# A relational graph layer: the tensor engine's announcements moved from the last matmul to a drain

### What is the reference?

```python
h = relu(layernorm(x))                      # x: 12500 nodes x 64, float32
W = einsum("rb,bio->rio", comp, basis)      # 64 relations, each 64 x 64
msg = h[src] * edge_weight                  # 200000 edges, sorted by dst
s = segment_sum(msg, etype * N + dst, R * N).reshape(R, N, 64)
g = relu(einsum("rni,rio->no", s, W) + bias)
y = g + relu(h @ res_w.T + res_b)
out = x + batchnorm(y) * gamma + beta       # mean and variance over the nodes
```

### What does the change do?

The last matmul of a product, of a unit and of a head group no longer raises the semaphore. A `drain` of TensorE behind it does.

```diff
--- before.py
+++ after.py
@@ -1291,7 +1291,8 @@
                     e.wait_ge(s_xo, ch + 1)
                     e.wait_ge(s_p2, X0 + ch + 1)
                 three_parts(b, lambda px, pw: xp[:, ch, px, n0:n0 + P],
-                            lambda px, pw: wp[:, pw, c * CLS:(c + 1) * CLS, :].rearrange("p r f -> p (r f)")).then_inc(s_pz, 1)
+                            lambda px, pw: wp[:, pw, c * CLS:(c + 1) * CLS, :].rearrange("p r f -> p (r f)"))
+                e.drain().then_inc(s_pz, 1)
 
             def residual(c):
                 b = bank(("r", c))
@@ -1415,7 +1416,7 @@
                         last = e.matmul(unit_psum(u)[h:h + F, 0:w], lhsT=rows, rhs=oh[:, t % NOH, 0:w],
                                         start=(k < 2), stop=(k >= size - 2))
                         if k == size - 1:
-                            last.then_inc(s_agg, 1)
+                            e.drain().then_inc(s_agg, 1)
                         if t in epi_after:
                             n = epi_after.index(t)
                             if n in done_from:
@@ -1433,7 +1434,7 @@
                         last = e.matmul(head_psum(t), lhsT=ab[:, t % NABS, :, :].rearrange("p a f -> p (a f)"),
                                         rhs=hoh[:, t % NHOH, 0:w], start=True, stop=True)
                         if head_last[t]:
-                            last.then_inc(s_hagg, 1)
+                            e.drain().then_inc(s_hagg, 1)
                     elif kind == "relations":
                         if r[0] == 0:
                             e.wait_ge(s_wf, 16)
```

### What did one profiled run look like?

How to read it: one execution, slowest core, us unless ns; L and a number is a source line. 1 busy time by engine, 2 the same in 40 slices (tenths; PEclk the granted TensorE clock), 3 DMA queues, 4 the chain that set the end, 5 groups by cost and what they waited for, 6 DMA issues and landing times. The chain is left out here.

```text
span 2561.0 us, 29441 instructions
## 1 busy us (share of the span) xinstructions
PE 1644.7 (64%) x6521; PEld 821.3 (32%) x6571; DVE 1041.8 (41%) x3400; ACT 1002.3 (39%) x2898; POOL 1476.7 (58%) x1567
## 2 busy tenths in 40 slices
PE   1257777777777777466576767577767697862423
PEld 1223223223323232244344334334333343331212
DVE  0422223233333321455565456536456373622323
ACT  0245543333333332756565445436355252500001
POOL 7254555545555454366666666666666666666663
PEclk9987788888887886555555655575665657575656
DMA  8157777777877774111111111111111111111111
GB/s 141 30 200 272 273 278 291 275 272 298 296 280 276 267 299 153 47 44 43 40 41 41 37 31 43 38 28 43 32 34 44 23 43 28 35 24 40 40 40 62
DMA packets 148577, 308.68 MB, mean 121 GB/s; under 512 B 52012, under 2 KB 52295, under 8 KB 148078
## 3 DMA queue, kind: packets, MB, share of 16 engines
q1 hardware_dynamic: 84242, 233.16, 23.9%
q0 software_dynamic: 49568, 50.86, 10.7%
q10 hardware_dynamic: 14588, 22.76, 3.2%
HBM read 80.28 MB, written 226.35 MB: 120 GB/s over the span
## 5 line engine op out<-in xcount | busy, mean ns | idle before, releaser
L642 POOL DMA_INDIRECT shared<-z_table,idx_all x1021 | 970.5, 951 | 595.4 <-issue 283.8
L614 POOL DMA_INDIRECT acc<-in_x,idx_all x520 | 493.2, 948 | 451.3 <-DMA head_rows<-acc 300.5
L788 ACT ACTIVATE res<-res,hw 128x64 f32<-128x64 f32 x1056 | 357.0, 426 | 212.6 <-issue 129.4
L1283 PE MATMUL zps<-wp,res 128*128 128x512 bf16 x1361 | 364.1, 412 | 107.2 <-issue 64.6
L1144 DVE TENSOR_SCALAR shared<-iota,rel_all,wgt_all 128x36 f32<-128x36 f32 (+9 forms) x1035 | 309.3, 332 | 302.3 <-remote 179.4
L1433 PE MATMUL mps<-wp,res 128*128 128x160 f32 (+4 forms) x432 | 212.3, 598 | 144.6 <-issue 76.9
L679 ACT ACTIVATE zst<-zps 128x512 f32<-128x512 f32 (+1 forms) x332 | 191.2, 605 | 261.0 <-PE zps L1283 113.4
L1433 PE MATMUL zps<-wp,res 128*128 128x160 f32 (+4 forms) x414 | 209.4, 610 | 108.6 <-issue 75.8
L1153 DVE TENSOR_SCALAR wp<-iota,rel_all,wgt_all 128x160 f32<-128x160 f32 (+4 forms) x528 | 211.5, 402 | 137.2 <-remote 78.7
L1283 PEld LDWEIGHTS zps<-wp,res 128*128 128x128 bf16 x1395 | 137.6, 104 | 314.2 <-issue 123.4
L1283 PE MATMUL mps<-wp,res 128*128 128x512 bf16 x628 | 182.8, 424 | 86.0 <-issue 41.3
(11 more groups left out here) (225 smaller groups left out, 1440.5 us busy)
## 6 DMA issues: line engine op xcount, KB each, us to landing
z_table<-zst SPq DMA_DIRECT2D x388, 512.0 KB
wp<-z_table SPq DMA_DIRECT2D x1536, 0.2 KB
head_rows<-acc SPq DMA_DIRECT2D x66, 256.0 KB
res<-head_rows ACTq DMA_DIRECT2D x64, 256.0 KB
shared<-z_table,idx_all POOLq DMA_INDIRECT x1021
acc<-in_x,idx_all POOLq DMA_INDIRECT x520
wp<-z_table ACTq DMA_DIRECT2D x256, 0.2 KB
zst<-in_x ACTq DMA_DIRECT2D x12, 256.0 KB
```

The lines of the kernel that those rows point to most:

```text
L614: e.indirect_dma_start(out=ring[:, b % NRING, i, :], out_offset=None, in_=x, in_offset=bass.IndirectOffsetOnAxis(ap=idx_first[:, t:t + 1] ...
L642: e.indirect_dma_start(out=ys[:, q % NY, :], out_offset=None, in_=table[:, :], in_offset=bass.IndirectOffsetOnAxis(ap=idx_all[:, col:col + ...
L788: last = e.activation(ab[:, t % NABS, a, :], hs[:, n % 2, i, :], ACT.Relu, scale=hw[:, n % 2, 0, i, a:a + 1], bias=hw[:, n % 2, 1, i, a:a ...
L1283: last = e.matmul(to, lhsT=stationary(px, pw), rhs=moving(px, pw), start=(a == 0), stop=(a == 2))
```

### How long did it take before?

| what | value |
|---|---|
| median of three runs | 2536.53 us (2534.69 to 2537.45) |
| the profiled execution's own time | 2563.02 us |
| its span | 2561.0 us |
| PE (TensorE matmul) busy | 1644.7 us, 64% |
| POOL (GpSimd) busy | 1476.7 us, 58% |
| DVE (VectorE) busy | 1041.8 us, 41% |
| ACT (ScalarE) busy | 1002.3 us, 39% |
| mean granted TensorE clock | 0.686 |
| DMA | 308.68 MB, mean 121 GB/s |

### What happened to the run time?

Run time went up by 6.2%.

The kernel became slower: 2696.05 us against 2538.02 us, medians of eight runs each. The ratio is 1.0615, with a 95% interval of 1.0596 to 1.0635, so 151 to 161 us were lost. The profiled execution after has a span of 2698.5 us against 2561.0 us, 137.5 us more. These rows of its page are the busy times, the 40 slices and the costliest groups. The group `L642` is the one of the earlier trace rows; the weight loads keep their length in the earlier trace rows, but the idle time ahead of them grew (unit tiles into `aps`: 229.6 to 333.3 us).

What follows compares the result with a forecast made beforehand. It took table stores to pace the first stage, and GpSimd and VectorE to hang on TensorE, in turn with one another, in the second. 2536.5 + 5 + 28 gave about 2570 us, range 2533 to 2635 us.

Steps and rivals of the forecast that it cites:

- That a drain keeps the next weight load from running ahead: On TensorE, both stages: its queue waits until the last matmul leaves the array; lost overlap is 104, 196 or 301 ns.
- The price of a product's drain: First stage: each of 784 drains costs TensorE 104 ns of lost overlap, 82 us together, called a lower bound.
- That stores pace the first stage and TensorE's idle quarter takes the drains: First stage: table stores set the pace, TensorE's idle time absorbs most of 82 us, and 5 us surface.
- The second stage's drains: Second stage: 259 units cost 51 us and about 190 head groups 57 us; about a quarter of 108 us surfaces, 28 us.
- The fixed tail that starts later: End of the kernel: from ScalarE's last head to the last row fetched, some 300 us, starting later when heads are slower.
- The rival with drains at twice the price and half surfacing: Second stage: doubled drain costs, half surfacing, add 108 us to 2536.5 us, giving 2645 us; no chance of its own given.
- The other rival: Both stages: TensorE's idle 30% to 40% takes every drain, time stays at 2537 us; within 0.2% had chance 0.2.

### Why was the prediction wrong?

The main cause of the measured 6.15% is the stop of TensorE at each drain. With every last matmul's own increment kept and drains that raise nothing put behind, the kernel took 1.0614 times the time before, the same as the change. With products announced one matmul late and no drain it took 1.0003 times.

- **That a drain keeps the next weight load from running ahead: right.** The next load after a drain begins 0.57 us after the last one's end, in rows of products that wait for nothing.
- **The price of a product's drain, taken as a hidden weight load, 0.104 us: too small.** Back-to-back products at the full clock are 0.65 us apart without and 0.90 us with drains: 0.25 us each, 196 us for 784 and not 82 us. I had called it a lower bound and then summed with it. The load is 0.1 us of the 0.25 us; the rest is not divided by any row. The Trainium skill, page "TensorE: Matmul & The Clock Gate", section "Step-by-step: what each phase is for", says that in a stream one matmul's drain runs under the next one's fill; by that rule a drain instruction would uncover what the stream hides, and the 0.25 us, more than the load alone, agree with it.
- **That stores pace the first stage and TensorE's idle quarter takes the drains, 5 us: wrong, and the step that failed.** With drains at the products alone the kernel lost 97 us, and with drains behind every second product 58 us: no slack took the first half. TensorE itself paces the stage. Before their copies ScalarE and VectorE waited 620 us in all for TensorE's products, and no wait on record ended with the landing of a store. I read "TensorE busy 76%, DMA 76%" as one limit at the DMA engines, while 76% is also the mean of two states. For some 24 us TensorE and the stores ran at full speed (346 to 397 GB/s at clock 1.00). Then for some 20 us both were slow (115 to 237 GB/s): products were announced up to 14.5 us after their last weight load there, TensorE had no free bank, and then its clock was halved. With 25% more bytes for each store the kernel became faster, 0.9814 times, which no stage that its stores pace can do.
- **Where the other half of the 196 us went, which the prediction gave to idle time in the shadow of stores.** In the two traces the products, from the first to the last, take 91 us more. Part of the rest was given back by the clock. Of the 784 products 130 started at half clock before, and 68 after; each is about 0.63 us longer than at the full clock, so 82 us became about 44 us, an estimate of 38 us given back. The remaining 67 us came out of TensorE's waits between products: its weight loads started over 3 us apart 34 times before and 8 times after. Before, 105 of 362 copies that waited for a product began over 3 us after its last weight load; with drains 6 of 564 did, so the banks come free sooner. That this is what shortened the waits was not tested by itself, and the division into 38 and 67 us is an estimate from one trace each.
- **The second stage's drains, 108 us on TensorE, a quarter of it surfacing, 28 us: near, with the wrong parts.** The 108 us took about 190 head groups at 0.301 us and 259 units at 0.196 us. There are 159 head groups, and a drain behind one costs 0.27 us. Behind a unit it cost up to about 0.6 us, where the next unit tile could have started together with the last; its mean is not measured. With these drains alone the kernel lost 40 us by the medians (18 to 52 us by the interval), and the gathers from the table took 50 us more from first to last. The granted clock gives nothing back there, 0.57 after 0.59 in the middle 500 us. Here too the drains ended late announcements: GpSimd had 74 waits of 171.9 us before its gathers whose releaser the profile does not name (they end at updates of `s_agg`), and has none after; but its idle time before the gathers grew from 595.4 to 664.2 us. How the 40 us divide between units and head groups was not tried.
- **The fixed tail that starts later: right.** ScalarE's wait for the batch norm is 305.5 us long, and was 309.2 us.
- **The rival with drains at twice the price and half surfacing, 2645 us,** came nearer than the forecast but put all of the loss in the second stage, where only about a third of it is. The other rival, that idle time takes every drain and the time stays at 2537 us, failed in both stages. It spoke of 30% to 40% idle; TensorE's busy times of 303.6 of 400 us and 353.9 of 500 us leave 24% and 29%. The prediction also called TensorE the busiest engine but GpSimd in the second stage, where it is busier than GpSimd's 313.8 us. Neither slip moved the sum.

### What carries over to other kernels?

A drain on TensorE cost about a quarter of a microsecond behind these products and head tiles, whoever waited for it, while an increment on the next matmul in place of the last cost nothing that shows; so count the drains and multiply before asking who needs the signal. A busy share of 76% on two engines in the same stage can be a mean of fast and slow stretches: look at stretches of a few microseconds, with the granted clock and GB/s, before calling one of them the limit. A wait whose releaser the profile does not name is not yet a wait for DMA: look which semaphore ended it. And compare the start of a copy with the loads of the product that it waits for.

### What did the runs show of the hardware?

- A product's announcement can come long after its last weight load: 0.7 us as a rule, but over 3 us for 105 of 362 in the kernel without drains, and up to 17.7 us. With a drain behind each product it was over 3 us for 6 of 564. The cause stays open.
- Extra DMA traffic made the kernel faster. 128 KB more with each 512 KB store gave a mean granted clock of 0.96 in the first stage against 0.84, and 2495.18 us against 2543.72 us. TensorE's weight loads started over 3 us apart 11 times in that stage against 34 times. That the fewer long waits are why the clock stayed up was not tested by itself, and with every second product drained there were 36 at a clock of 0.90.
- Drains raised the granted clock too: 0.84 without, 0.90 with every second product drained, 0.93 with all.
- A drain behind the same three matmuls of 512 columns costs 0.25 us at the full clock and 0.26 us at half: its price did not scale with the clock.
